# Repeated fp16 products of keys on TensorE in two waits of the last image

### Which function is being tuned?

```python
x = x + conv_scan_block(_gn(x))                  # for every image
t = _to_tokens(x)                                # 1024 tokens x 64
t = t + _L1_attn_ref(_ln_t(t))                   # softmax(v v^T) v
t = t + _L1_ffn_ref(_ln_t(t), router_w, router_b, expert_w, expert_b)

def _L1_ffn_ref(x, router_w, router_b, expert_w, expert_b):
    router_probs = jax.nn.softmax(x @ router_w + router_b, axis=-1)
    top_p, top_i = jax.lax.top_k(router_probs, K)          # K = 2 of E = 8
    top_p = top_p / jnp.sum(top_p, axis=-1, keepdims=True)
    expert_out = jnp.einsum('bnd,edc->bnec', x, expert_w) + expert_b
    gathered = jnp.take_along_axis(expert_out, top_i[..., None], axis=2)
    return jnp.einsum('bnk,bnkc->bnc', top_p, gathered)
```

### Which lines change?

TensorE gets a helper that repeats a product of the first 128 columns of keys_hl with its first 512 columns, into the two banks of pA in turn, and starts each product anew, so that nothing is accumulated. No semaphore is waited for or raised. It is called in the last image alone, 22 times between the turned attention output and router_rows, and 14 times between the logits and the turned gates. Nobody reads pA after that. The experts' bias is summed in PSUM ahead of the turned expert sums, before as after.

```diff
@@ -800,6 +800,10 @@
                     last = pe.matmul(sums_of(hh)[:, i * P:i * P + P], yT[:, (hh * 2 + i) * P:(hh * 2 + i) * P + P],
                                      ident[:], start=False, stop=i == 1)
                 last.then_inc(s["moe_made"], 1)
+
+            def keep_clock(times):
+                for i in range(times):
+                    pe.matmul(pA[:, half(i % 2)], keys_hl[:, 0:P], keys_hl[:, 0:HALF], start=True, stop=True)
 
             front_pairs(0)
             pe.wait_ge(s["setup_act"], 1)
@@ -895,8 +899,10 @@
                 if m + 2 < J:
                     scores(B - 1, UNIT_ORDER[2 * m + 4:2 * m + 6])
             attended_tokens(B - 1)
+            keep_clock(22)
             router_rows(B - 1)
             logits(B - 1)
+            keep_clock(14)
             gate_columns(B - 1)
             for j in range(4):
                 turned(B - 1, j)
```

### What did one profiled run look like?

The page is one execution under the profiler, slowest core; times in us unless marked ns, Lnnn a source line. Parts: engine busy times, 40 slices in busy tenths (PEclk is TensorE's granted clock), DMA queues, the critical chain, the costliest instruction groups (busy, mean ns, idle before and its releaser), DMA issues.

```text
span 317.8 us, 3664 instructions
## 1 busy us (share of the span) xinstructions
PE 267.6 (84%) x1079; PEld 124.2 (39%) x1079; DVE 231.9 (73%) x502; ACT 186.4 (59%) x322; POOL 16.1 (5%) x18
## 2 busy tenths in 40 slices
PE   4698998897859999788999997989999689992596
PEld 3443433342333224445332454543235255222464
DVE  7554499962447998888989989798999968006461
ACT  1628982984297384886645769747492465651160
POOL 7000120000200000002000000200000000000000
PEclk9999999999779999999999999999999979996579
DMA  6200000000000000000000000000000000000000
GB/s 193 33 0 3 0 0 0 0 1 0 0 1 2 0 0 3 0 0 3 33 1 0 0 0 0 0 0 33 2 0 0 1 0 2 34 0 2 0 0 33
DMA packets 4343, 3.02 MB, mean 10 GB/s; under 512 B 2276, under 2 KB 3432, under 8 KB 4328
## 3 DMA queue, kind: packets, MB, share of 16 engines
q1 hardware_dynamic: 4328, 2.84, 3.0%
HBM read 1.79 MB, written 1.05 MB: 9 GB/s over the span
## 4 chain that ended last, share of the span: by engine, by line
PE 51%; DVE 24%; ACT 17%; issue 6%; DVEq 0%; POOL 0%; ACTq 0%; POOLq 0%
PE pA L541 8%; PE pC L737 7%; PE pC L588 5%; PE pB L668 4%; PE pD L727 4%; PE pD L728 3%; PE pD L772 3%; PE pB L697 3%; PE pC L762 2%; PE pB L541 2%; DVE ln_p L1120 2%; PE pC L596 2%; PE pB L713 2%; ACT db L346 2%; PE pC L800 2%
## 5 line engine op out<-in xcount | busy, mean ns | idle before, releaser
L420 ACT ACTIVATE probs<-pD 128x512 f32<-128x512 f32 x64 | 37.6, 593 | 35.9 <-PE pD L728 35.5
L737 PE MATMUL pC<-probs,v 128*64 128x512 f32 x128 | 34.5, 616 | 1.3 <-issue 0.6
L727 PE MATMUL pD<-keys_hl 128*128 128x512 f16 x64 | 24.6, 384 | 1.6 <-ACT probs L420 1.6
L728 PE MATMUL pD<-keys_lh,keys_hl 128*128 128x512 f16 x64 | 24.3, 379 | 0.0
L588 PE MATMUL pC<-xpad,wconv_pair 128*128 128x512 f32 x48 | 22.0, 608 | 0.2
L772 PE MATMUL pD<-ident,xpad 128*128 128x128 f32 x128 | 19.5, 301 | 2.7 <-issue 2.4
L1197 DVE TENSOR_TENSOR xpad<-xpad,gate 128x512 f32<-128x512 f32 x32 | 20.0, 685 | 0.4 <-PE pD L772 0.2
L772 PEld LDWEIGHTS pD<-ident,xpad 128*128 128x128 f32 x128 | 15.4, 153 | 12.3 <-issue 11.5
L443 ACT ACTIVATE probs<-pD 128x512 f32<-128x512 f32 x32 | 17.7, 593 | 4.1 <-PE pD L772 4.0
L281 POOL TENSOR_TENSOR bcp_t<-hs 16x1024 f32<-16x1024 f32 x4 | 10.0, 2508 | 189.0 <-DVE x L1089 157.2
L727 PEld LDWEIGHTS pD<-keys_hl 128*128 128x128 f16 x64 | 6.2, 97 | 28.7 <-ACT probs L420 18.0
(11 more groups left out here) (216 smaller groups left out, 558.2 us busy)
## 6 DMA issues: line engine op xcount, KB each, us to landing
x_tok<-in_x_dram SPq DMA_DIRECT2D x4, 256.0 KB, 3.7
out_dram<-x SPq DMA_DIRECT2D x3, 256.0 KB, 2.0
out_dram<-x SPq DMA_DIRECT2D x2, 128.0 KB, 1.7
hs<-in_L_conv_conv_w_dram SPq DMA_DIRECT2D x2, 96.0 KB
hs<-in_L_conv_conv_w_dram SPq DMA_DIRECT2D x1, 192.0 KB
w_in<-in_L_conv_w_in_dram SPq DMA_DIRECT2D x2, 64.0 KB
expert<-in_L_ffn_expert_w_dram SPq DMA_DIRECT2D x2, 64.0 KB
bias_blk<-in_L_ffn_expert_b_dram SPq DMA_DIRECT2D x8, 2.0 KB
```

Of the source, the lines that this page charges most:

```text
L420: act.activation(probs[:, m, half(hh)], pD[:, half(u % 2)], ACT.Exp, scale=KEY_SCALE ** -2, accum_out=o_s[:, m, hh:hh + 1]).then_inc(s["pr ...
L727: pe.matmul(bank, own, keys_hl[:, half(hh)], start=True, stop=False)
L728: pe.matmul(bank, own, keys_lh[:, half(hh)], start=False, stop=True).then_inc(s["sc_made"], 1)
L737: last = pe.matmul(pC[hh * C:hh * C + C, 0:HALF], v1[:, m, 0:C], probs[:, m, half(hh)], start=m == 0, stop=m == J - 1)
```

### What were the times without the change?

| | before |
|---|---|
| time, median of 3 | 320.57 us |
| profiled execution's own time | 319.54 us |
| its span | 317.8 us |
| mean granted TensorE clock | 0.955 |
| PE busy | 267.6 us (84%) |
| DVE busy | 231.9 us (73%) |
| ACT busy | 186.4 us (59%) |
| chain that ended last | PE 51%, DVE 24%, ACT 17%, issue 6% |

### What did the forecast say?

In the last image TensorE idles during VectorE's chain, so the work behind runs at half clock. Full clock wins 0.5 (router transposes), 1.6 (logits) and 1.1 (turned tokens), sum 3.2 us, 1.0%: predicted 317.2 us, range 315.4 to 320.2.

### What happened to the run time?

Faster: a run takes 0.75% less time than it did.

| | before | after |
|---|---|---|
| time, median of 20 runs each | 319.61 us | 317.71 us |
| lowest | 318.08 us | 315.04 us |
| ratio | | 0.9925, 95% interval 0.9905 to 0.9944 |
| profiled execution's own time | 319.54 us | 316.02 us |
| its span | 317.8 us | 313.4 us |

By the ratio the change wins 2.4 us.

What follows compares the result with a forecast made beforehand.

Steps and rivals of the forecast that it cites:

- its rival: Last image, both waits: such products do not hold the clock, batches end 1.9 and 2.2 us late, 324.5 us; no own chance.
- From the first router transpose to the first logit: Last image, router transposes at full clock: 1.28 us against 1.82, so 0.5 us won.
- logits: Last image, logits at full clock as in the third step: 1.95 us against 3.58, so 1.6 us won.
- turned tokens, up to the experts: Last image: at full clock TensorE follows VectorE's pace, with ScalarE's eviction between, and starts the last about 1.1 us sooner.
- gates and experts: Last image: VectorE's gate chain does not change and the experts ran at full clock already, so nothing won.
- The first batch: Wait before the first router transpose: 22 products take 4.75 us in 5.46 idle, so they fit and delay nothing.
- The step that failed: Last image: clock expected to stay full, so the 14 products take 3.0 us in the 3.8 between logits' end and gates.

### Why was the prediction right, and where one of its steps was not?

The forecast was 317.2 us, 1% less than before, within 315.4 to 320.2. Measured were 317.71 us, by the ratio 0.75% less. That the two times lie so near each other is in part luck: the forecast started from 320.57 us, 1.0 us above the later median of 319.61, and that made up for most of a gain forecast too large. (The sum of 3.2 us from 320.57 would be 317.4, and the 1.9 and 2.2 us of its rival would make 324.7, not 324.5.)

**The cause.** Before the change, VectorE carries the chain of the last image for 5.5 us while TensorE is idle, the granted clock falls from 1.00 to 0.50 (2.4 to 1.2 GHz) about 2 us into that wait, and router transposes, logits and most of the turned tokens run at half clock. With the added products the first two run at full clock and the turned tokens as well. With the same number of products, made 8 columns wide instead of 512, the first 22 occupied TensorE for 0.69 instead of 4.91 us, the clock fell as before, and the stretch from the attended tokens' transposes to the last sum took 29.23 us (29.20 before, 25.89 with the change). That shows TensorE's work in the waits as the cause. The Trainium skill, "TensorE: Matmul & The Clock Gate", section "What's actually happening", tells of two levels of the clock, with activity releasing the throttle. The windows of this stretch agree: 0.50 or 1.00, except in windows where it changes.

**The terms of the sum.** From the first router transpose to the first logit 0.5 us were forecast and 0.54 measured; logits 1.6 and 1.63; turned tokens, up to the experts, 1.1 and 1.16; gates and experts nothing and nothing. The sum was 3.2 us, and the stretch became 3.3 us shorter in two traces. In a second set of executions of both kernels, on one chip, the median span went from 317.2 to 313.9 us, which is 3.3 as well.

**The first batch.** The 22 products ahead of the router transposes were put at 4.75 us in a wait of 5.46. They took 4.91 with the flight of the last, and TensorE was idle for 0.72 us behind them. The pace is the one read off the score products ahead of the change, 0.22 us from one to the next. The same page of the Trainium skill, section "Wait — 56ns, not 53.3ns?", has 215.7 ns from start to start for 512 columns at full clock. The trace agrees: without the 0.38 us that one such product is in flight, 4.53 us are left for the 21 steps between the 22, 0.216 us each.

**The step that failed: that with both batches in the waits the clock stays full ("I expect it to stay full").** It did not. The clock fell at about 294.8 us, at the end of the logits, and came back at about 298.2. So the 14 products behind the logits took 4.9 us and not 3.0, more than the wait of 3.8 us, and they stood in the chain that ended last. What TensorE did before the fall was a wait of 0.7 us, eight transposes, a wait of 0.2 us and sixteen products of 8 moving columns. The 14 have no part in the fall: without them the clock fell at the end of the logits as well. With 4 wide products ahead of the logits and 4 in the middle of them the clock stayed at 1.00 from there to the experts and the 14 took 3.19 us, so it was that light stretch, as far as one execution shows. The forecast had taken the same lines in the third image as proof that logits run at full clock; there wide products of the scan block (L668, L541) stand right before and behind them, in the kernel before:

```profile
183.51 1.88 PE L668 MATMUL pB<-bu,center 128*128 128x512 f32 x4
...
188.39 1.98 PE L541 MATMUL pB<-q,center 128*128 128x512 f32 x4
```

**Why that miss cost nothing.** When the gates are done, VectorE needs about 0.7 us for the first scaled slot before TensorE has anything on the path; only the gates' transpose, which is used much later, could run sooner. The 14 held TensorE until 0.8 us after the gates were there (299.35 against 298.51 us). From VectorE's first slot to the experts it took 6.08 us, and 6.08 in the kernel with 8 more wide products among the logits, where the 14 ended before the gates.

**The two waits are not a sum.** With the 22 alone the stretch took 27.52 us (1.7 less than before), with the 14 alone 28.71 (0.5 less, in one trace; its times were not shorter, ratio 1.0029, 0.9998 to 1.0061), with both 25.89 (3.3 less). The 14 pay only behind the 22: started at half clock, with the 22 left out, they held TensorE for 1.5 us after the gates were there; behind the 22, for 0.8 us, which cost nothing. And the 22 alone lose part of their gain, since the clock then comes back later in the turned tokens: 7.71 us from the first slot to the experts, 7.24 before, 6.08 with both.

**What the sum lacked: time outside the span.** Of the 3.3 us only 2.4 arrived in the time. Time minus span is 1.72 us before and 2.4 to 2.6 with the change, also with the narrow products, which have the same number of instructions and no gain; so TensorE's work is not what adds it. With the 22 alone it was 1.76 us, with the 14 alone 2.22. With the 22 and 14 narrow ones at the end of the program it was 1.70, and in one execution with 44 extra products 1.71, which speaks against the number of instructions; but those two ran on another chip than the rest. What the cause is stays open. The rows of the profile's page cannot show it; it has to be taken from time and span side by side.

**The other side.** The forecast's rival was that such products do not hold the clock, which would make 324.5 us. For the first wait it was refuted: the clock was at 1.00 from 289 to 294 us. In the second the clock had fallen when the 14 began, but it came back within them, and they ended 0.8 us late and not 2.2.

### What carries over to other kernels?

Where TensorE waits for other engines and has half-clock work behind, filling the wait with work that nobody reads won here just what that work then took less; price it by the same lines at full clock elsewhere in the trace, and check that the same kind of work stands around them there. Look at what stands ahead of each wait, since products begun at half clock can overrun it (the 14 took 5.57 us so, 3.19 at full clock), and look at what TensorE is first needed for, since an overrun up to that point was free here. Compare time minus span of both kernels before the last microsecond is explained by the trace.

### What was not expected of the hardware?

- A stretch of matmul instructions with a busy share of 1.00 in the profile (293 to 294 us, 12 matmuls and 11 weight loads) led into a fall of the clock at 294.8 us: here the busy share of TensorE did not tell that the clock would hold.
- The clock's return differed with the same work: in the kernel before it came 3.6 us after the turned tokens began, with the 22 products alone 5.7 us.
- Time minus span moved by up to 0.9 us (1.72 to 2.64) between programs that differ in a few TensorE instructions.
